# Value products behind the fourth score product of the next step, head groups turned half a step later

## The edit

In the first three attentions the value products of the step before stand behind the fourth score product and its maxima, instead of behind the second. The turn of head groups 0 to 2 and the division after it stand half a step later. The last attention is as it was.

```diff
         for g in range(G - 1):
-            IN_ATT.setdefault(8 * g + 8, []).insert(0, f"uturn{g}")
-            IN_ATT.setdefault(8 * g + 9, []).insert(0, f"unorm{g}")
+            IN_ATT.setdefault(8 * g + 9, []).insert(0, f"uturn{g}")
+            IN_ATT.setdefault(8 * g + 10, []).insert(0, f"unorm{g}")
...
                         score(b, s, j)
                         for entry in found[j:j + 1] if j < 3 else found[3:]:
                             maxima(b, entry)
-                        if j == (3 if b == B - 1 else 1) and s >= 1:
+                        if j == 3 and s >= 1:
                             values(b, s - 1)
                         if j % 2:
                             at_half(2 * s + j // 2)
```

## The computation

```python
dWd = ((h_lang @ Wdd.T + bdd) * DELTA_SCALE).reshape(B, BN, D)
dWu = ((h_lang @ Wdu.T + bdu) * DELTA_SCALE).reshape(B, D, BN)
down = relu(einsum('bld,bnd->bln', x, Wd + dWd) + bd)
x = x + einsum('bln,bdn->bld', down, Wu + dWu) + bu
...
y = gamma * rmsnorm(x) + beta                     # gamma, beta, alpha from the condition
q, k, v = split(y @ W_q.T), split(y @ W_k.T), split(y @ W_v.T)
attn = softmax(scale * einsum('bnqd,bnkd->bnqk', q, k), axis=-1)
o = einsum('bnqk,bnkd->bnqd', attn, v)
x = x + a_alpha * (o.transpose(0, 2, 1, 3).reshape(b, l, dm) @ W_o.T)
y = f_gamma * rmsnorm(x) + f_beta
x = x + f_alpha * ((silu(y @ gate_w.T) * (y @ hidden_w.T)) @ out_w.T + out_b)
```

## Where the time went without the edit

| what | value |
|---|---|
| time, median of 3 | 587.27 us (586.88 to 588.28) |
| the profiled execution: its time, its span | 584.81 us, 583.0 us |
| PE busy | 512.9 us (88%) |
| DVE busy | 342.1 us (59%) |
| ACT busy | 268.9 us (46%) |
| row maxima, DVE L1076, 256 of them | 163.3 us, 683 ns each |
| exponentials, ACT L852, 256 of them | 136.3 us, 601 ns each |
| score products, PE L687, 256 of them | 87.1 us, 390 ns each |
| value products, PE L697, 512 matmul records | 69.1 us |

### Its profile

One profiled execution on the slowest core, in us unless ns is written; L12 is line 12 of the kernel. 1 busy time (PEld: TensorE's weight loads), 2 busy tenths in 40 slices (PEclk: granted clock), 3 DMA queues, 4 the chain that ended last, 5 costly groups with the idle time before them and its releaser, 6 DMA issues.

```text
span 583.0 us, 6837 instructions
## 1 busy us (share of the span) xinstructions
PE 512.9 (88%) x2535; PEld 282.4 (48%) x2535; DVE 342.1 (59%) x594; ACT 268.9 (46%) x476; POOL 122.2 (21%) x112
## 2 busy tenths in 40 slices
PE   6899567889999789989897999898979998896896
PEld 4666355312324557743245677333356763223784
DVE  2445544586877366678674666786746668733311
ACT  2445523412675333266752422667524227592521
POOL 0311540520230012232400122324001220000131
PEclk9999868556999969999999799999997999999899
DMA  9998634940013840010138400100492001000001
GB/s 290 372 407 267 197 104 135 254 98 2 1 56 110 220 105 1 0 38 2 55 110 227 97 1 1 37 2 1 146 232 57 1 1 37 2 1 1 0 1 36
DMA packets 43488, 53.95 MB, mean 93 GB/s; under 512 B 5888, under 2 KB 40448, under 8 KB 41536
## 3 DMA queue, kind: packets, MB, share of 16 engines
q1 hardware_dynamic: 41168, 51.03, 29.3%
q10 hardware_dynamic: 1712, 1.70, 0.9%
q0 software_dynamic: 576, 0.79, 0.5%
HBM read 37.62 MB, written 15.73 MB: 92 GB/s over the span
## 4 chain that ended last, share of the span: by engine, by line
PE 65%; DVE 13%; ACT 7%; DMA 4%; issue 3%; SPq 3%; POOL 1%; ACTq 1%; POOLq 0%; DVEq 0%
PE ps L747 11%; PE ps L670 10%; PE ps L697 9%; DVE negmax L1076 7%; PE ps L687 6%; PE ps L752 5%; ACT probs L852 5%; PE ps L729 4%; PE ps L634 3%; PE ps L733 2%; DMA dw_scr<-dw_out 2%; PE ps L522 2%; PE ps L648 2%; PE ps L718 1%; PE ps L533 1%
## 5 line engine op out<-in xcount | busy, mean ns | idle before, releaser
L1076 DVE TENSOR_REDUCE negmax<-ps 128x1 f32<-128x512 f32 x256 | 163.3, 683 | 63.4 <-PE ps L670 60.9
L852 ACT ACTIVATE probs<-ps 128x512 f32<-128x512 f32 x256 | 136.3, 601 | 89.8 <-PE ps L687 89.2
L670 PE MATMUL ps<-kst,qst 96*128 96x512 bf16 x256 | 103.4, 437 | 16.6 <-DVE negmax L1076 15.0
L687 PE MATMUL ps<-qst,kst 98*128 98x512 bf16 x256 | 87.1, 390 | 3.1 <-ACT probs L852 3.1
L697 PE MATMUL ps<-probs,vaug 128*32 128x512 f32 x512 | 69.1, 612 | 4.8 <-ACT probs L852 3.4
L1279 POOL TENSOR_TENSOR acts<-act,acts 128x512 fp32r<-128x512 f32 x32 | 41.1, 1285 | 132.8 <-ACT acts L864 132.8
L670 PEld LDWEIGHTS ps<-kst,qst 96*128 96x128 bf16 x256 | 22.7, 102 | 78.6 <-DVE negmax L1076 64.4
L687 PEld LDWEIGHTS ps<-qst,kst 98*128 98x128 bf16 x256 | 22.1, 99 | 72.8 <-ACT probs L852 53.1
L864 ACT CAST acts<-act 128x512 fp32r<-128x512 f32 x32 | 19.8, 620 | 59.7 <-DVE act L1153 59.7
L1153 DVE TENSOR_TENSOR act<-ps,sg 128x512 f32<-128x512 f32 x32 | 22.1, 691 | 40.0 <-PE ps L752 40.0
L747 PE MATMUL ps<-ys,gw 128*128 128x512 f32 x128 | 42.4, 456 | 1.7 <-ACT ys L844 1.7
(11 more groups left out here) (151 smaller groups left out, 656.4 us busy)
## 6 DMA issues: line engine op xcount, KB each, us to landing
dd_in<-in_L_cond_Wdu SPq DMA_DIRECT2D x8, 1024.0 KB, 7.9
dd_in<-in_L_cond_Wdd SPq DMA_DIRECT2D x7, 1024.0 KB, 7.6
qst<-qk_scr SPq DMA_DIRECT2D x7, 768.0 KB, 6.2
kst<-qk_scr SPq DMA_DIRECT2D x7, 768.0 KB, 9.0
qk_scr<-qs SPq DMA_DIRECT2D x8, 384.0 KB, 5.5
qk_scr<-ks SPq DMA_DIRECT2D x6, 384.0 KB, 6.2
xnat<-in_x SPq DMA_DIRECT2D x4, 512.0 KB, 6.8
qk_scr<-qs SPq DMA_DIRECT2D x8, 256.0 KB, 5.4
```

Of the source, the lines that this page charges most:

```text
L670: pe.matmul(ps[:, bank, :], qst[0:KMAX, h, t * P:(t + 1) * P], kst[0:KMAX, h, :], start=True, stop=True).then_inc(max_ready, 1)
L687: pe.matmul(ps[:, score_bank(b, t), :], kst[0:KALL, 4 * g + j, kt * P:(kt + 1) * P], qst[0:KALL, 4 * g + j, :], start=True, stop=True).the ...
L852: nc.scalar.activation(probs[:, s % NPR, j, :], ps[:, score_bank(b, t), :], ACT.Exp, scale=SCALE).then_inc(exp_done, 1)
L1076: nc.vector.tensor_reduce(negmax[:, h, t:t + 1], ps[:, bank, :], AX_X, ALU.max, negate=True).then_inc(max_read, 1)
```

## Expected

VectorE and TensorE taking turns to step 7, then a loop of scores, exponentials and values, set the time. 587.3 us, less 4.2 won from step 8, plus 1.8 lost before, gave 584.9 us, range 581.0 to 588.8.

## Timing with the edit

Run time went up by 1.2%.

The changed kernel takes 594.65 us (median of 4, 594.36 to 596.27) against 587.08 us for the kernel before in the same comparison (585.12 to 588.28): ratio 1.0122, 95% interval 1.0091 to 1.0152. It is 7.6 us slower.

A forecast was written before the change was run, and what follows sets the result against it.

The forecast's parts named there:

- the size of the loss in steps 1 to 7: First three attentions, while maxima run: 0.6 us lost per attention, 1.8 us in three.
- joined blocks before the down, up and sum stages: Steps 1 to 7: value products joined to these stages lose 0.9 us per attention.
- the input transposes that became separate: Steps 1 to 7: value products and input transposes no longer stand together, 0.3 us won per attention.
- strongest way to slower: Steps 1 to 7: joined blocks cost full 0.99 us three times per attention, 8.9 us, near 592 us; slower had chance 0.24.
- The gain in steps 8 to 15: First three attentions, from step 8: 1.4 us net won per attention, 4.2 us in three.
- the loop of these steps: From step 8: value products 0.99, score to exponential 0.43, exponential 0.60, fourth score 0.28, together 2.30 us; 0.26 us less per step.
- 0.15 us lost after each of two query and key stages: From step 8: after each long stage the fourth score waits for a bank, about 0.15 us comes back.
- The half step of the head groups' turns: The turn of a head group stays beside its value products, so its half step costs nothing.
- The wait of the value products for the fourth exponential: From step 8: this wait, part of what leaves ScalarE idle 0.50 us, is gone with the change.
- the subtraction on GpSimd: From step 8: its 2.62 us must end before the query product goes on, and may cap part of the gain.

The follow-up runs named there:

- the second part changed alone: Against the kernel before: value products behind the fourth score only from step 8 on, head groups 1 and 2 turned half a step later; 587.67 us, ratio 1.0003.

## Afterwards

### Why the prediction was wrong

The prediction was 584.9 us, 2.4 us faster, with a range of 581.0 to 588.8 us. Measured were 594.65 us, 7.6 us slower.

**The main cause.** In steps 1 to 7 of the first three attentions VectorE takes row maxima from two banks that TensorE fills. The value products, 1.0 us of TensorE work that these maxima do not need, had filled time in which TensorE would have waited for VectorE. Behind the fourth score they stand, in steps 4 and 5, directly before the adapter's down and up products, two more such blocks of about 1.5 us (273.71 to 275.21 us for down). In step 7 they stand behind the product that turns the maxima instead of ahead of it. VectorE runs dry over the long joined block (idle for 1.70 us behind the up products, 0.96 us before), and afterwards TensorE waits for maxima again (0.73 us in step 5). With the value products put back in steps 4, 5 and 7 alone the kernel took 587.15 us against 586.78 us before (ratio 1.0002, 0.9980 to 1.0024), though everything else of the change was kept. With the change kept and only the down and up products moved half a step earlier, the stretch of steps 1 to 7 (from the transposes of the previous result, L768, to the square sums, L608) fell from 29.71 to 27.94 us, where the kernel before has 27.06 us. With the value products late in step 7 alone it rose by 0.81 us.

**The step that failed: the size of the loss in steps 1 to 7.** The prediction named joined blocks before the down, up and sum stages as the loss, but gave each join 0.3 us, and took 0.3 us off again for the input transposes that became separate: 0.6 us per attention. The stretch lost 2.65 us. The 0.3 us was the difference between 0.99 us of value products and the 0.69 us gap that VectorE showed behind them in step 1. There VectorE had only two maxima in hand. In steps 4 and 5 it had more: in the kernel before it worked from 265.52 to 271.41 us without a gap, over the value products of step 4, and after the relu cast it did four maxima in 2.65 us while those of step 5 ran, so that both blocks were hidden wholly. Joining them to the next stage cost 29.71 - 27.94 = 1.77 us, 0.89 us per join in the mean; by the lengths of the steps it was 0.57 us in step 4 and 1.20 us in step 5, and why it divides so was not tested. Step 7 has its own mechanism, which the prediction did not have: the wait for the last maximum, covered by the value products before, is bare after, 0.68 us, and costs 0.81 us.

The prediction's strongest way to slower gave the joined blocks their full price, 0.99 us three times per attention or 2.97 us; steps 4, 5 and 7 together lost 2.59 us. It had been ranked as the exception, from a row of another step. Its sum, near 592 us, was too low all the same, since it still counted 4.2 us won from step 8 on; that it came near 594.65 us is luck in part, as its price for step 7 stood for a mechanism that it didn't name.

**The gain in steps 8 to 15 did not come.** The prediction expected the loop of these steps to shrink from 2.56 to 2.30 us in some six steps, with 0.15 us lost after each of two query and key stages, and took 1.4 us won per attention (these terms themselves make 6 x 0.26 - 2 x 0.15 = 1.26 us). With the value products late only from step 8 on, the stretch from the square sums to the value projection (L648) took 27.32 us against 27.16 us, 0.16 us lost, and in the changed kernel 27.44 us, 0.28 us lost. The loop fell from 2.56 to 2.40 us: value products 1.00 us, score to exponential 0.42 us, exponential's start to the fourth score 0.66 us, and that score to the value products 0.32 us. The prediction had 0.60 and 0.28 us for the last two, 0.10 us too little.

In the changed kernel's trace there are four undisturbed intervals from one block of value products to the next, not six, and they win 0.67 us together. The two intervals that hold query and key stages go from 4.73 and 4.72 us to 5.25 and 5.29 us, together 1.09 us lost instead of 0.3 us. TensorE is what ends last there: from the first score after the stage it needs 302.73 - 301.65 = 1.08 us to the fourth score, 0.32 us to the value products and 0.99 us for them, 2.39 us. Before, two scores, the value products and two more scores took 296.56 - 294.77 = 1.79 us with no wait. The interval with the norm's row transposes goes from 2.56 to 2.87 us, and the two ends together win 0.45 us. That gives 0.28 us lost.

**What held.** The half step of the head groups' turns costs nothing: with the turns alone moved, both stretches stayed at 27.06 and 27.16 us and the kernel took 587.94 us, ratio 1.0013 (0.9985 to 1.0042). The wait of the value products for the fourth exponential did go (in the changed kernel they start 0.32 us after the fourth score, with no wait shown), and the subtraction on GpSimd did not cap the gain: the query products ran through without a wait (298.79 to 301.65 us). TensorE's clock had no part in the loss: it was granted at 1.00, the upper level of 2.4 GHz, in every stretch compared of the second and third attention, and at a mean of 0.94 over the first in both kernels.

The Trainium skill, Perfetto Trace Analysis, section Optimization Strategy, advises to find the gaps of the most contended engine within the stretch in question and what blocks it. The traces agree that the stretch matters: ScalarE's 0.50 us gap of steps 8 to 15 is real, but closing it to 0.33 us won only 0.67 us per attention, and more than that was lost around the query and key stages (1.09 us) and in steps 4, 5 and 7 (2.59 us).

### What to carry to other kernels

Where two engines pass buffers back and forth, look at where a block of one engine's other work stands: here 0.99 us of it was free where the partner still had maxima in store, and cost 0.89 us in the mean directly before another such block. Size such a move from the timeline of each step it touches, not from one step that looks alike; look for what the engine has in store when the block begins, and for a wait that the block now covers. And try a change that is meant for one phase of a loop in that phase alone, with its ends and long stages counted: here even that phase lost 0.16 us, though its undisturbed steps became shorter.

### What the runs showed of the hardware

The trace is repeatable to a degree that the times aren't: the same stretch at a granted clock of 1.00 took 27.04 to 27.06 us in the kernel before, with the turns moved alone and with the second part changed alone, while the times of whole executions of one kernel spread over several microseconds. Part of that spread is the clock elsewhere: the stretch from L648 of the first attention to L768 of the second, which no edit touches, took 61.43 us at a mean granted clock of 0.92 before and after the change, and 63.07 and 63.06 us at 0.89 in the profiled executions with the turns alone moved and with the down and up products moved away.

More banks may do what the reordering could not; no run here shows it. In the last attention the value products stand behind the fourth score as well, but the scores have five banks instead of three; the timeline of the changed kernel there:

```profile
520.26 6.03 ACT L852 ACTIVATE probs<-ps 128x512 f32<-128x512 f32 x12 [0.72 <-PE ps L687]
...
522.80 1.07 PE L697 MATMUL ps<-probs,vaug 128*32 128x512 f32 x8
...
524.76 1.07 PE L697 MATMUL ps<-probs,vaug 128*32 128x512 f32 x8
```

ScalarE does twelve exponentials in 6.03 us without a gap, and the value products stand 1.96 us apart against 2.40 us with three banks. The last attention differs in more than the banks, as it has no front stages and an order of its own, and no run changed the number of banks alone. In the first three attentions the other banks are taken by the front stages; whether one can be freed there was not tried.
